# Row sums taken as the last feature of the second product, and five pairs made on chip instead of four

## What was changed

The row sums are no longer added up by VectorE. The y of the second product is made without its last feature: that feature is subtracted from the 63 others (in `stacked`), which moves every feature of a row of h by the same amount and leaves the layer norm as it was, and the last column of `y_sb` stays 1. The last feature of `adj @ y` is then the row sum; each batch copies it out and sets it to 0 before its layer norm. Five pairs are made and five loaded. Three of the made ones (`STAGED`) go the way of before; the other two (`DIRECT`, the second and fourth of a panel) are made by VectorE alone with 16 transposes of 32x256, each from one quadrant to another. The order of the pairs alternates between loaded and made. ScalarE's copy of y now stands in the copies of the panel's second staged pair, which is its third made one.

```diff
-MADE = [(0, 0), (0, 2), (2, 0), (2, 2)]
+MADE = [(0, 0), (0, 2), (2, 0), (2, 2), (4, 0)]
 LOADED = [(c, t) for c in range(CHUNKS) for t in (0, 2) if (c, t) not in MADE]
 MADES = len(MADE)
 LOADS = len(LOADED)
-TAKEN = [("loaded", 0), ("made", 0), ("loaded", 1), ("loaded", 2), ("made", 1),
-         ("loaded", 3), ("made", 2), ("loaded", 4), ("loaded", 5), ("made", 3)]
+TAKEN = [("loaded", 0), ("made", 0), ("loaded", 1), ("made", 1), ("loaded", 2),
+         ("made", 2), ("loaded", 3), ("made", 3), ("loaded", 4), ("made", 4)]
 SECOND_AFTER = [0, 1, 1, 1, 1, 1, 1, 1, 1, 2]
 PIECE_ORDER = [0, 2, 4, 1, 3]
+DIRECT = [1, 3]
+STAGED = [v for v in range(MADES) if v not in DIRECT]
...
-RESIDUAL_FROM = 2 * MADES
+RESIDUAL_FROM = 2 * len(STAGED)
 def gnn_kernel(nc, adj, adj_rows, x, matrices, columns, lines, out):
...
         def rows(ap):
             return ap.rearrange("p (k d) -> p k d", d=D)
+        def features(ap):
+            return rows(ap)[:, :, 0:D - 1]
+        def last_feature(ap):
+            return rows(ap)[:, :, D - 1]
         def e_tile(c, t, h):
             at = c * BANK + (t * HALVES + h) * D
             return e_ht[:, at:at + D]
...
                 pair = loaded_count(k, u, m)
                 if not isinstance(pair, int) or pair >= BUFFERS:
                     sp.wait_ge(rows_used, pair + (1 - BUFFERS))
-                    sp.wait_ge(rows_summed, pair + (1 - BUFFERS))
                 sp.dma_start(loaded_pair(u * LOADS + m), adj_rows[bass.ds(pair * P, P), :]
                              ).then_inc(rows_landed[(u * LOADS + m) % BUFFERS], 16)
...
                                     base=0, pattern=[[-1, P]], channel_multiplier=1).then_inc(ident_ready, 1)
             pool.wait_ge(ident_ready, 2)
             nc.gpsimd.tensor_tensor(stacked[:, :], ident[:, 0:D], ident[:, D:P], ALU.add).then_inc(ident_ready, 1)
+            pool.wait_ge(ident_ready, 3)
+            nc.gpsimd.tensor_tensor(stacked[:, 0:D - 1], stacked[:, 0:D - 1],
+                                    stacked[:, D - 1:D].to_broadcast([P, D - 1]), ALU.subtract).then_inc(ident_ready, 1)
             def twice_x_and_beta(part):
...
                                             beta_sb[:, :].unsqueeze(1).to_broadcast([P, ROWS8, D]),
                                             ALU.add).then_inc(x2_step, 1)
-            for n in range(PANELS * MADES):
-                pool.wait_ge(blocks_turned, n + 1)
+            for m in range(PANELS * len(STAGED)):
+                n = m // len(STAGED) * MADES + STAGED[m % len(STAGED)]
+                pool.wait_ge(blocks_turned, m + 1)
                 if n >= MADE_BUFFERS:
                     pool.wait_ge(made_used, n + 1 - MADE_BUFFERS)
-                    pool.wait_ge(made_summed, n + 1 - MADE_BUFFERS)
                 for q, r in POOL_BLOCKS:
                     last = nc.gpsimd.tensor_copy(quadrant_column(made_pair(n), r, q),
-                                                 quadrant_column(blocks_of(n), q, r))
+                                                 quadrant_column(blocks_of(m), q, r))
                 last.then_inc(pool_placed, 1)
-                if RESIDUAL_FROM <= n < RESIDUAL_FROM + 2 * CHUNKS:
-                    pool.wait_ge(pool_placed, n + 1)
-                    twice_x_and_beta(n - RESIDUAL_FROM)
-                    pool.wait_ge(x2_step, n - RESIDUAL_FROM + 1)
+                if RESIDUAL_FROM <= m < RESIDUAL_FROM + 2 * CHUNKS:
+                    pool.wait_ge(pool_placed, m + 1)
+                    twice_x_and_beta(m - RESIDUAL_FROM)
+                    pool.wait_ge(x2_step, m - RESIDUAL_FROM + 1)
             with pool.Fori(1, CHUNKS - 1) as k:
                 for slot in range(SLOTS):
...
                 nc.scalar.copy(chunk(xt, c), acc[:, c, :]).then_inc(xt_copied, 1)
-            def place(k, n, first, end):
+            def place(k, u, s, first, end):
+                n = u * MADES + STAGED[s]
                 if first == 0:
-                    u, v = divmod(n, MADES)
-                    act.wait_ge(blocks_turned, made_count(k, u, v) + 1)
+                    act.wait_ge(blocks_turned, staged_count(k, u, s) + 1)
                     if not isinstance(k, int) or n >= MADE_BUFFERS:
-                        act.wait_ge(made_used, made_count(k, u, v) + (1 - MADE_BUFFERS))
-                        act.wait_ge(made_summed, made_count(k, u, v) + (1 - MADE_BUFFERS))
+                        act.wait_ge(made_used, made_count(k, 0, n) + (1 - MADE_BUFFERS))
                 for q, r in ACT_BLOCKS[first:end]:
                     last = nc.scalar.copy(quadrant_column(made_pair(n), r, q),
-                                          quadrant_column(blocks_of(n), q, r))
+                                          quadrant_column(blocks_of(u * len(STAGED) + s), q, r))
                 if end == len(ACT_BLOCKS):
                     last.then_inc(act_placed, 1)
...
             def copy_y(done):
                 act.wait_ge(y_summed, done)
-                nc.scalar.copy(y_sb[:, :], y_ps).then_inc(y_copied, 1)
+                nc.scalar.copy(features(y_sb[:, :]), features(y_ps)).then_inc(y_copied, 1)
             def round_of_copies(k):
                 for u in range(SLOTS):
                     before = u > 0 or not isinstance(k, int) or k > 0
-                    for v in range(MADES):
-                        n = u * MADES + v
-                        if v == 1 and before:
+                    for s in range(len(STAGED)):
+                        if s == 1 and before:
                             copy_yt(k * SLOTS + u, u + 1)
-                            place(k, n, 0, BLOCKS_BEFORE_Y)
+                            place(k, u, s, 0, BLOCKS_BEFORE_Y)
                             copy_y(k * SLOTS + u)
-                            place(k, n, BLOCKS_BEFORE_Y, len(ACT_BLOCKS))
+                            place(k, u, s, BLOCKS_BEFORE_Y, len(ACT_BLOCKS))
                         else:
-                            place(k, n, 0, len(ACT_BLOCKS))
+                            place(k, u, s, 0, len(ACT_BLOCKS))
             round_of_copies(0)
             with act.Fori(1, ROUNDS) as k:
...
         @block.vector
         def _(dve):
             nc.vector.memset(zeros[:, :], 0.0)
+            nc.vector.memset(y_sb[:, :], 1.0)
             nc.vector.memset(eps_sb[:, :], EPS).then_inc(zeros_ready, 1)
             dve.wait_ge(small_loaded, 3 * 16)
...
                                         ALU.add).then_inc(e_ready, 1)
-            def turn_blocks(k, n):
-                if isinstance(k, int) and n >= SLOTS * MADES:
-                    k, n = k + 1, n - SLOTS * MADES
-                u, v = divmod(n % (SLOTS * MADES), MADES)
-                more = n // (SLOTS * MADES)
-                dve.wait_ge(landed[u][MADE[v][0]], k * 16 + (16 + 16 * more))
+            def turn_staged(k, m):
+                if isinstance(k, int) and m >= SLOTS * len(STAGED):
+                    k, m = k + 1, m - SLOTS * len(STAGED)
+                u, s = divmod(m % (SLOTS * len(STAGED)), len(STAGED))
+                more = m // (SLOTS * len(STAGED))
+                dve.wait_ge(landed[u][MADE[STAGED[s]][0]], k * 16 + (16 + 16 * more))
+                if not isinstance(k, int) or k > 0 or m >= MADE_BUFFERS:
+                    dve.wait_ge(act_placed, staged_count(k, 0, m) + (1 - MADE_BUFFERS))
+                    dve.wait_ge(pool_placed, staged_count(k, 0, m) + (1 - MADE_BUFFERS))
+                nc.vector.transpose(blocks_of(m), panel_pair(u, *MADE[STAGED[s]])).then_inc(blocks_turned, 1)
+            def turn_direct(k, u, v):
+                n = u * MADES + v
+                dve.wait_ge(landed[u][MADE[v][0]], k * 16 + 16)
                 if not isinstance(k, int) or k > 0 or n >= MADE_BUFFERS:
-                    dve.wait_ge(act_placed, made_count(k, 0, n) + (1 - MADE_BUFFERS))
-                    dve.wait_ge(pool_placed, made_count(k, 0, n) + (1 - MADE_BUFFERS))
-                nc.vector.transpose(blocks_of(n), panel_pair(u, *MADE[v])).then_inc(blocks_turned, 1)
-            def sum_pair(k, u, c, t, pair):
-                return nc.vector.tensor_reduce(panel_sums(k, u, c, t, 0, 2 * HALVES),
-                                               pair.rearrange("p (k j) -> p k j", j=HALVES * P),
-                                               AX.X, ALU.add)
-            def round_of_sums(k, last=False):
+                    dve.wait_ge(made_used, made_count(k, 0, n) + (1 - MADE_BUFFERS))
+                for q, r in BLOCKS:
+                    last = nc.vector.transpose(quadrant_column(made_pair(n), r, q),
+                                               quadrant_column(panel_pair(u, *MADE[v]), q, r))
+                last.then_inc(direct_turned, 1)
+            def round_of_made(k, last=False):
                 for u in range(SLOTS):
-                    for kind, m in TAKEN:
-                        if kind == "loaded":
```

(53 more changed lines are left out.)

## The program it belongs to

```python
# x: 5120 x 64, adj: 5120 x 5120, float32
u = par_u[0] * par_u[1] * (diag_u[:, None] * ego_u @ W_u) + ego_u      # first 2048 rows
i = par_i[0] * par_i[1] * (diag_i[:, None] * ego_i @ W_i) + ego_i      # the other rows
e = concatenate([u, i])
h = adj @ (adj.T @ e)
x = _layernorm(x + _layernorm(h) * ln_gamma + ln_beta + x)
hid = tanh(concatenate([x, t], axis=1) @ W1 + b1)
XB = x @ B.T
u_comm = adj @ XB - sum(adj, axis=1, keepdims=True) * XB
x = _layernorm(x + hid @ W2 + b2 + u_comm)
```

## The kernel as it stood

| what | value |
|---|---|
| median of 3 runs | 667.39 us (666.83 to 668.2) |
| profiled execution | 667.17 us, span 665.4 us |
| busy: PE, DVE, ACT, POOL | 592.7, 388.4, 301.2, 288.8 us |
| DMA in most slices of the first pass | 416 to 419 GB/s |
| bytes moved | 255.05 MB |
| chain that ended last | DMA of `adj_rows` 35%, PE L773 20%, PE L713 12%, PE L685 16% |
| PE busy from 100 to 140 us | 36.36 of 40 us |

### One profiled run, no edit

One profiled execution on the slowest core, in us unless ns is written; L12 is line 12 of the kernel. 1 busy time (PEld: TensorE's weight loads), 2 busy tenths in 40 slices (PEclk: granted clock), 3 DMA queues, 4 the chain that ended last, 5 costly groups with the idle time before them and its releaser, 6 DMA issues.

```text
span 665.4 us, 10990 instructions
## 1 busy us (share of the span) xinstructions
PE 592.7 (89%) x3485; PEld 261.6 (39%) x3485; DVE 388.4 (58%) x597; ACT 301.2 (45%) x739; POOL 288.8 (43%) x687
## 2 busy tenths in 40 slices
PE   5468998888998888988888988999999999999874
PEld 5234444444444444444444444434342233333221
DVE  3677797787887787887777978456750000000017
ACT  2556766667766667766567656421122200000001
POOL 0556888656755656656557656200000000002404
PEclk9779999999999999999999999999999999999998
DMA  8999999999999999999999996039999979999992
GB/s 317 419 418 416 415 418 414 416 416 416 414 419 417 417 417 417 416 418 418 418 417 416 417 417 270 32 133 424 420 420 422 393 295 423 422 421 422 420 423 92
DMA packets 44527, 255.05 MB, mean 383 GB/s; under 512 B 4944, under 2 KB 5328, under 8 KB 21328
## 3 DMA queue, kind: packets, MB, share of 16 engines
q1 hardware_dynamic: 44496, 254.68, 93.5%
HBM read 253.35 MB, written 1.31 MB: 383 GB/s over the span
## 4 chain that ended last, share of the span: by engine, by line
PE 54%; DMA 39%; SPq 4%; ACT 1%; issue 1%; DVE 1%
DMA scratch<-in_adj_rows 35%; PE acc L773 20%; PE acc L713 12%; PE bank_a L685 8%; PE bank_v L685 8%; DMA ring<-in_adj 4%; SPq L298 3%; PE bank_y L722 2%; PE acc L826 1%; PE bank_y L659 1%; PE bank_v L652 1%; PE bank_v L815 1%; PE bank_y L815 1%; ACT e_ht L512 1%; ACT e_ht L493 0%
## 5 line engine op out<-in xcount | busy, mean ns | idle before, releaser
L376 POOL COPY scratch<-scratch 32x256 f32<-32x256 f32 x640 | 252.9, 395 | 155.0 <-DVE scratch L559 113.9
L563 DVE TENSOR_REDUCE sums_part<-scratch 128x1024 f32 (+1 forms) x200 | 234.7, 1207 | 81.3 <-DMA scratch<-in_adj_rows 81.2
L437 ACT COPY scratch<-scratch 32x256 f32<-32x256 f32 x640 | 257.6, 402 | 49.4 <-DVE scratch L559 36.8
L713 PE MATMUL acc<-ring,y_sb 128*64 128x512 f32 x800 | 202.4, 595 | 0.4 <-ACT y_sb L450 0.4
L773 PE MATMUL acc<-ring,scratch 128*64 128x512 f32 x800 | 177.6, 594 | 4.6 <-DMA ring<-in_adj 3.9
L685 PE MATMUL bank_v<-scratch,e_ht 128*64 128x256 f32 x800 | 109.7, 399 | 29.1 <-DMA scratch<-in_adj_rows 28.8
L685 PE MATMUL bank_a<-scratch,e_ht 128*64 128x256 f32 x800 | 106.2, 387 | 16.8 <-DMA scratch<-in_adj_rows 16.6
L773 PEld LDWEIGHTS acc<-ring,scratch 128*64 128x64 f32 x800 | 57.6, 137 | 116.1 <-issue 106.5
L559 DVE STREAM_TRANSPOSE scratch<-ring 128x1024 f32<-128x1024 f32 x80 | 98.7, 1234 | 0.0
L685 PEld LDWEIGHTS bank_v<-scratch,e_ht 128*64 128x64 f32 x800 | 56.7, 142 | 101.0 <-DMA scratch<-in_adj_rows 47.8
L685 PEld LDWEIGHTS bank_a<-scratch,e_ht 128*64 128x64 f32 x800 | 55.5, 138 | 89.0 <-DMA scratch<-in_adj_rows 39.2
(11 more groups left out here) (68 smaller groups left out, 196.4 us busy)
## 6 DMA issues: line engine op xcount, KB each, us to landing
ring<-in_adj SPq DMA_DIRECT2D x180, 1024.0 KB, 12.9
scratch<-in_adj_rows SPq DMA_DIRECT2D x120, 512.0 KB, 11.0
xrow<-in_x SPq DMA_DIRECT2D x1, 1280.0 KB, 5.6
out_rows<-xrow SPq DMA_DIRECT2D x5, 256.0 KB, 2.0
columns_sb<-in_columns SPq DMA_DIRECT2D x1, 181.5 KB, 5.5
matrices_sb<-in_matrices SPq DMA_DIRECT2D x1, 128.0 KB, 5.5
lines_sb<-in_lines SPq DMA_DIRECT2D x1, 66.5 KB, 7.0
```

The source lines that it names most:

```text
L376: last = nc.gpsimd.tensor_copy(quadrant_column(made_pair(n), r, q), quadrant_column(blocks_of(n), q, r))
L437: last = nc.scalar.copy(quadrant_column(made_pair(n), r, q), quadrant_column(blocks_of(n), q, r))
L563: return nc.vector.tensor_reduce(panel_sums(k, u, c, t, 0, 2 * HALVES), pair.rearrange("p (k j) -> p k j", j=HALVES * P), AX.X, ALU.add)
L713: last = pe.matmul(acc[h * D:(h + 1) * D, c, :], y_sb[:, f * D:(f + 1) * D], piece(u, c, f, h), start=False, stop=False, skip_group_check= ...
```

## Timing with the edit

New time over old: 1.0519, so slower.

The changed kernel takes 702.21 us (700.46 to 702.77), 1.0519 times the kernel before on the same chip, 95% interval 1.0495 to 1.0543: 35 us slower. The profiled execution has a span of 700.7 us.

A forecast was written before the change was run, and what follows sets the result against it. The prediction took TensorE with its wait for y to bound the first pass: 19 panels at 19.5 to 19.6 us instead of 20.1 give 10 us, the first panel 1, normalisation costs 1 to 2; about 8 left, 659 us (648 to 673).

The forecast's parts named there:

- the fifth made pair takes 25 us off it: First pass: five loaded pairs instead of six cut a panel's DMA from 20.1 to 18.9 us, 25 us over twenty panels.
- the small transposes come every 0.35 to 0.37 us: VectorE's pairs: a 256-element transpose takes about 420 ns alone, neighbours overlap, so sixteen take 5.6 to 5.9 us.
- the overlap of 69 ns: VectorE: statistics of 217 ns came every 148 ns, so neighbouring small operations were taken to overlap by 69 ns.
- only VectorE's second pair is short of time: VectorE's two pairs share one buffer; the second starts once the first is used and has 6.0 us, which just fits.
- its other side: Small transposes without overlap, 0.43 us each: sixteen take 6.9 us, 0.9 us late per panel, 676 us; chance of slower 0.22.
- TensorE waits 1.6 us a panel for y: Second product: TensorE waits for three ScalarE block copies and y's copy, 1.6 us, so its panel goes from 17.8 to 19.5.
- the sum: First pass: 19 panels at 19.5 to 19.6 us instead of 20.1 give 10 us, the first panel 1 us.
- the row sums' own operations cost 1 to 2 us: Normalisation: two small operations on each batch, the first holding up DMA's restart, cost 1 to 2 us.

## Afterwards

### Why the prediction was wrong

It forecast 659 us (648 to 673); the kernel took 702.21 us. Its terms add up to a gain of 8.5 to 11.4 us, where it wrote about 8; that slip is small beside the miss.

The main cause: making two pairs a panel by VectorE alone put VectorE's program order on the path. In a panel VectorE has two groups of sixteen small transposes (7.14 and 7.17 us), three full ones (about 1.2 us each) and one wait of 3.56 us for GpSimd, together 21.5 us, where DMA had set 20.1. With all five pairs made by transpose and copies the kernel took 641.69 us (ScalarE's copy of y then comes earlier in the panel as well). With the two groups cut from 7.15 to 5.18 us each, by eight transposes of 32x512 that leave out the move to another quadrant (32 of the 128 partitions), and y copied ahead of ScalarE's block copies, it took 640.28 us. Copying y early alone left it at 696.49 us.

- **That DMA set the pace, and that the fifth made pair takes 25 us off it: right.** 667.4 to 641.7 us is 26 us, once nothing else stood in the way.
- **That the small transposes come every 0.35 to 0.37 us, sixteen in 5.6 to 5.9 us: wrong, this step failed first.** The size of one was right (434 ns against about 420), but the overlap of 69 ns was taken from statistics that all work on the full 128 partitions. Sixteen took 7.14 us, 446 ns each: within the group none began before the one ahead had ended. Each writes another quadrant than the one ahead, and that this is what it costs is seen in the kernel with 32x512 transposes, two to a quadrant: a step into another quadrant took 0.71 to 0.72 us and a step within it 0.59 us. The Trainium skill has the rule in VectorE: DVE Perf Modes, "Two Vector instructions with no wait between them": by a model given there, an instruction is held until all earlier ones have finished when one of its inputs starts in another quadrant than the first input of the last instruction that read the same memory, or its output in another one than the last output into it. The trace agrees: fifteen of a pair's sixteen would be held, and the first, which starts in the same quadrant as the full transpose ahead of it, began at 246.17 us, 0.08 us before that one ended.
- **That only VectorE's second pair is short of time: wrong, and this was the larger error.** The prediction priced the transposes at 0.43 us as its other side and came to 676 us; the kernel lost 26 us more. It had not followed VectorE's order back through GpSimd: the full transpose ahead of the first pair overwrites blocks that ScalarE and GpSimd must have placed, and these wait for TensorE to use VectorE's second pair of the panel before. So the two pairs and the wait between them form one ring. With y copied early, and VectorE's pairs put ahead of the full transposes that wait, the kernel fell from 696.49 to 666.38 us (21.5 to 20.18 us a panel) with every small transpose still there. The 26 us left above 640.28 us, where DMA sets the pace, are what the small transposes still cost in that order.
- **That TensorE waits 1.6 us a panel for y: right in size (1.60 to 1.68 us), wrong in what it is worth.** As long as VectorE is behind, the wait hides another: with y copied first the kernel took 696.49 us, only 5.7 us less. Where VectorE is not behind, it costs nearly its whole length, 31.6 us in all: with the 32x512 transposes (5.18 us a pair) and the wait left in, the kernel took 668.32 us, and without the wait 640.28. Of these 28 us some 11 are a lower TensorE clock, which the prediction had not in its sum; the rest is that a panel paced by TensorE took 19.78 to 19.86 us even at the full clock, against DMA's 18.87, where the sum had 19.5 to 19.6. So 659 us would have been missed by about 9 us even with transposes below the assumed cost.
- **That the row sums' own operations cost 1 to 2 us: not shown by themselves, the net was smaller.** With the new row sums alone the kernel took 668.25 us, 1.0006 times the time before (0.9996 to 1.0016), new operations and removed reductions together. That the reductions removed from the panels were not on the path was right: a panel took 20.06 us with them and 20.09 without.

### What to carry to other kernels

When an engine takes over work, follow its program order once round the loop, through the buffers, back to itself: an instruction that waits for another engine makes everything behind it wait, and idle time of 3.56 us in a busy engine can be part of the pace. Price a small instruction from rows that also change quadrant, and don't count an overlap that was read where they did not. When several paces lie within two microseconds of each other, take the waits away together as well as one by one: here copying y first gave 5.7 us alone, and 28 us once the transposes were cheap.

### What the runs showed of the hardware

- VectorE ran a 128x1024 transpose of float32 in 1245 ns and a 32x256 one, a sixteenth of the elements, in 434 ns. Making a pair with sixteen of these cost 7.15 us of VectorE against 1.25 us for the transpose in place, which leaves 3.3 us of copies to ScalarE and 3.44 us to GpSimd.
- After a wait of 1.60 to 1.68 us for y, TensorE's granted clock fell to half, 1.2 GHz, for about 3 us in five of the nineteen panels of the kernel after and in seven with the 32x512 transposes; with y copied first it fell in none. Matmul groups of the second product that take 1.08 us took 1.98 us then, and the panel 1.4 to 1.6 us more. What decides in which panel it falls was not found: the waits before were the same length in panels where it stayed up, and it also stayed up after waits of 1.86 to 1.87 us for VectorE with y copied first, and of 1.78 to 1.84 us for a row block in the kernel before.
